# First chunk of a decoder layer: retained product, input, gate and preactivation split by feature halves

**Profiler page.** How to read it: one execution, slowest core, us unless ns; L and a number is a source line. 1 busy time by engine, 2 the same in 40 slices (tenths; PEclk the granted TensorE clock), 3 DMA queues, 4 the chain that set the end, 5 groups by cost and what they waited for, 6 DMA issues and landing times.

```text
span 166.8 us, 5729 instructions; the slowest of 8 cores (166.2 to 166.8 us)
## 1 busy us (share of the span) xinstructions
PE 152.2 (91%) x2251; PEld 119.0 (71%) x2251; DVE 126.7 (76%) x534; ACT 82.5 (49%) x299; POOL 58.9 (35%) x142
## 2 busy tenths in 40 slices
PE   0499769999999999999999999999999999999883
PEld 0396346887788979968999998769976666566441
DVE  5679585789886689999987999796765467764493
ACT  3565722866377776665444763323362433136241
POOL 3743490442355557852172843130203100000300
PEclk9999999999999999999999999999999999999999
DMA  3999980000000000000000000000000000000000
GB/s 58 269 297 364 316 302 5 2 6 0 4 0 6 4 0 4 2 4 0 4 2 4 4 0 4 31 4 2 4 4 0 6 31 4 0 6 31 0 0 31
DMA packets 3338, 7.57 MB, mean 45 GB/s; under 512 B 496, under 2 KB 1648, under 8 KB 2928
## 3 DMA queue, kind: packets, MB, share of 16 engines
q1 hardware_dynamic: 3312, 7.22, 14.0%
HBM read 6.69 MB, written 0.52 MB: 43 GB/s over the span
## 4 chain that ended last, share of the span: by engine, by line
PE 66%; DVE 22%; ACT 4%; issue 3%; DMA 2%; POOL 1%; DVEq 0%; ACTq 0%; POOLq 0%
PE ps_rec L1173 18%; PE ps_rec L1194 13%; PE ps_rec L1199 8%; PE ps_a L1252 6%; PE ps_x L1212 5%; PE ps_rec L1302 4%; DVE rec L982 3%; PE ps_gu L1344 3%; PE ps_f L1218 2%; DVE gs_hi L801 2%; DVE gs_lo L805 2%; PE ps_x L1384 2%; DMA xin<-in_x 2%; DVE pseg L962 2%; DVE st L909 1%
## 5 line engine op out<-in xcount | busy, mean ns | idle before, releaser
L1173 PE MATMUL ps_rec<-warm 128*128 128x376 f16 (+1 forms) x243 | 66.2, 347 | 0.0
L598 ACT ACTIVATE ps_ring<-ps_rec 128x8 f32<-128x8 f32 x127 | 20.6, 162 | 59.4 <-PE ps_rec L1199 56.0
L1194 PEld LDWEIGHTS ps_rec<-gs_hi,a_hi 128*128 128x128 f16 x508 | 31.6, 96 | 18.4 <-DVE gs_hi L801 15.0
L1194 PE MATMUL ps_rec<-gs_hi,a_hi 128*128 128x4 f16 x508 | 42.7, 169 | 0.9 <-DVE gs_hi L801 0.7
L1194 PE MATMUL ps_rec<-gs_hi,a_lo 128*128 128x4 f16 x508 | 41.3, 167 | 0.0
L801 DVE SCALAR_TENSOR_TENSOR gs_hi<-tau,ps_ring 128x8 f16<-128x8 f32 x127 | 21.2, 167 | 19.4 <-ACT ps_ring L598 17.8
L1194 PEld LDWEIGHTS ps_rec<-gs_hi,a_lo 128*128 128x128 f16 x508 | 32.7, 97 | 0.0
L1199 PE MATMUL ps_rec<-gs_lo,a_hi 128*128 128x4 f16 x508 | 32.8, 169 | 0.0
L805 DVE TENSOR_TENSOR_SCAN gs_lo<-ps_ring,gs_hi 128x24 f16<-128x24 f32 x127 | 26.2, 206 | 4.3
L1173 PEld LDWEIGHTS ps_rec<-warm 128*128 128x128 f16 x243 | 20.9, 97 | 8.3
L1199 PEld LDWEIGHTS ps_rec<-gs_lo,a_hi 128*128 128x128 f16 x508 | 21.3, 97 | 0.0
(11 more groups left out here) (201 smaller groups left out, 280.8 us busy)
## 6 DMA issues: line engine op xcount, KB each, us to landing
w_in<-in_gate SPq DMA_DIRECT2D x1, 1024.0 KB, 9.7
w_in<-in_up SPq DMA_DIRECT2D x1, 1024.0 KB, 12.0
w_in<-in_down SPq DMA_DIRECT2D x1, 1024.0 KB, 14.9
xin<-in_x SPq DMA_DIRECT2D x4, 128.0 KB, 10.0
cin<-in_ctx SPq DMA_DIRECT2D x1, 512.0 KB, 6.9
out<-ot SPq DMA_DIRECT2D x4, 128.0 KB, 1.7
wk<-in_wk SPq DMA_DIRECT2D x1, 256.0 KB, 4.5
wv<-in_wv SPq DMA_DIRECT2D x1, 256.0 KB, 4.9
```

Source lines behind the costliest of these rows:

```text
L598: act.activation(state, halves(ps_rec[s.p], s)[:, :, k * B:(k + 1) * B], ACT.Tanh, scale=1.0 / PRE_SCALE).then_inc(s_state, 1)
L1173: pe.matmul(spare[:, 0:w], warm[:, 0:P], warm[:, 0:w], start=not add, stop=True, skip_group_check=add)
L1194: pe.matmul(out(m), w[:, k2, m * P:(m + 1) * P], gs_hi[q][:, :, k2, 2], start=False, stop=False, skip_group_check=True)
```

**Starting point.**

| | us |
|---|---|
| time, median of 3 runs | 168.92 (168.69 to 169.03) |
| the profiled execution: its time | 168.64 |
| its span, slowest core (core 1) | 166.8 |
| its span, all cores | 166.2 to 166.8 |

**Task.**

```python
def step(carry, xs):                       # over the 128 time steps
    r, state = carry
    qt, kt, vt = xs                        # q = layernorm(x), k = v = ctx
    r = decay * r + kt * vt
    retained = (qt * r).reshape(B, D)
    inp = retained @ Wi.T + bi
    gate = jax.nn.sigmoid(inp @ Wg.T + bg)
    blended = gate * state + (1.0 - gate) * inp
    state = jnp.tanh(blended @ A.T + inp @ Bm.T)
    out = state @ Wo.T + bo
    return ((r, state), out)

x = x + attn(layernorm(x))                 # RWKV WKV scan
x = x + xattn(layernorm(x), ctx, ctx)      # the recurrence above
x = x + ffn(layernorm(x))                  # silu(gate) * up, then down
```

**Patch.** For the first chunk alone, each of the transposed norm, the input and the gate gets its two feature halves in two different PSUM banks, and each half has a semaphore count of its own. The retained product, the evacuation of the input and of the gate, and the gated input are done half by half. The projections take the source half as their outer loop (`from_half`), as does the preactivation of the first chunk, so that the four matmuls of source half 0 can start when that half is there. The counts of the later chunks are shifted by one (`by_half`), and their work is as before. VectorE has the parts of `recurrence_weights` in other places: part 0 ahead of the residual, part 1 ahead of the normalisation, part 2 behind the retained product, part 3 behind the gated input. Of the nine filler matmuls between the attention output and the gate, five are gone: four are left ahead of the transposition of the norm.

```diff
+        def by_half(s):
+            return s.c + H
+        def kept_bank(h):
+            return (ps_x, ps_f)[h][:, 0:FIRST.n]
+        def inp_bank(m):
+            return (ps_x, ps_gu[1])[m][:, 0:FIRST.n]
+        def gate_bank(m):
+            return (ps_f, ps_gu[0])[m][:, 0:FIRST.n]
...
 # ScalarE
+            def evac_inp_half(h):
+                act.wait_ge(pe_inp, h + 1)
+                act.activation(inp[FIRST.p][:, h, 0:FIRST.n], inp_bank(h), ACT.Identity, bias=cols[:, 5, h:h + 1])\
+                    .then_inc(s_inp, 1)
+            def evac_gate_half(h):
+                act.wait_ge(pe_gate, h + 1)
+                act.activation(tau[FIRST.p][:, h, 0:FIRST.n], gate_bank(h), ACT.Tanh, bias=bgh[:, h:h + 1], scale=0.5)\
+                    .then_inc(s_tau, 1)
...
-                (evac_k, SECOND), (evac_inp, FIRST), (evac_gate, FIRST),
+                (evac_k, SECOND), (evac_inp_half, 0), (evac_inp_half, 1), (evac_gate_half, 0), (evac_gate_half, 1),
...
 # VectorE
+            def retained_half(h):
+                s = FIRST
+                dve.wait_ge(pe_xn2T, h + 1)
+                dve.wait_ge(s_retr, 1)
+                dve.tensor_tensor(tokens(ret[s.p], s)[:, h], kept_bank(h).rearrange("p (t b) -> p t b", b=B),
+                                  rseg[s.set][:, h, :, 1:s.seg].rearrange("p b t -> p t b"), ALU.mult).then_inc(s_ret, 1)
+            def gated_half(h):
+                dve.wait_ge(s_tau, h + 1)
+                w = slice(0, FIRST.n)
+                dve.tensor_tensor(ginp[FIRST.p][:, h, w], tau[FIRST.p][:, h, w], inp[FIRST.p][:, h, w], ALU.mult)\
+                    .then_inc(s_ginp, 1)
...
-                (quotient, dve, FIRST), (retention, FIRST), (residual1, FIRST),
-                (stats2, FIRST), (norm2, dve, FIRST), (retained, FIRST), (recurrence_weights, 0),
-                (recurrence_weights, 1), (recurrence_weights, 2), (recurrence_weights, 3), (gated_inp, dve, FIRST),
+                (quotient, dve, FIRST), (retention, FIRST), (recurrence_weights, 0), (residual1, FIRST), (stats2,
+                FIRST), (recurrence_weights, 1), (norm2, dve, FIRST), (retained_half, 0), (retained_half, 1),
+                (recurrence_weights, 2), (gated_half, 0), (gated_half, 1), (recurrence_weights, 3),
                 (fill, 0),
...
 # TensorE
             def norm2_T(s):
                 wait(pe, s_xn[1], s.c + 1)
+                if s is FIRST:
+                    for h in range(H):
+                        pe.transpose(kept_bank(h), xn2[s.p][0:s.n, h * P:(h + 1) * P], ident[0:s.n, 0:s.n])\
+                            .then_inc(pe_xn2T, 1)
+                    return
                 transposes(ps_x, xn2[s.p], s).then_inc(pe_xn2T, 1)
+            def from_half(bank, w, src, k, done):
+                for m in range(H):
+                    last = pe.matmul(bank(m), w[:, k, m * P:(m + 1) * P], src[FIRST.p][:, k, 0:FIRST.n], start=(k == 0),
+                                     stop=(k == H - 1))
+                    if k == H - 1:
+                        last.then_inc(done, 1)
+            def inp_from(k):
+                pe.wait_ge(ld_w["wi"], 16)
+                pe.wait_ge(s_ret, k + 1)
+                from_half(inp_bank, wi, ret, k, pe_inp)
+            def gate_from(k):
+                pe.wait_ge(ld_w["wg"], 16)
+                pe.wait_ge(s_inp, k + 1)
+                from_half(gate_bank, wg, inp, k, pe_gate)
+            def first_preactivation(gated, k):
+                if gated:
+                    pe.wait_ge(s_ginp, k + 1)
+                else:
+                    pe.wait_ge(s_prep, 1)
+                w, src = ((ab, inp), (an, ginp))[gated]
+                for m in range(H):
+                    last = pe.matmul(halves(ps_rec[FIRST.p], FIRST)[:, m], w[:, k, m * P:(m + 1) * P],
+                                     src[FIRST.p][:, k, 0:FIRST.n], start=(not gated and m == 0 and k == 0), stop=False,
+                                     skip_group_check=True)
+                if gated and k == H - 1:
+                    last.then_inc(pe_rec, 1)
...
                 + [(keep_warm, 8 * WARM_N), (att_out, FIRST, 0), (att_out, FIRST, 1),
-                (keep_warm, 6 * WARM_N), (norm2_T, FIRST), (keep_warm, 2 * WARM_N), (inp_mm, FIRST, 0),
-                (inp_mm, FIRST, 1), (keep_warm, WARM_N), (gate_mm, FIRST, 0), (gate_mm, FIRST, 1),
-                (preactivation, FIRST, 0, 0), (preactivation, FIRST, 0, 1),
-                (preactivation, FIRST, 1, 0), (preactivation, FIRST, 1, 1),
+                (keep_warm, 4 * WARM_N), (norm2_T, FIRST), (inp_from, 0), (inp_from, 1), (gate_from, 0), (gate_from, 1),
+                (first_preactivation, False, 0), (first_preactivation, False, 1), (first_preactivation, True, 0),
+                (first_preactivation, True, 1),
```

More of the change, by code:

```diff
@@ L394, in gated_inp @@
         def gated_inp(eng, s):
-            wait(eng, s_tau, s.c + 1)
+            wait(eng, s_tau, by_half(s))
             w = slice(0, s.n)
@@ L669, in exp_bonus @@
                 last.then_inc(s_exp, 1)
+            def evac_inp_half(h):
[6 more added lines that the diff above has]
+                    .then_inc(s_tau, 1)
             def evac_inp(s):
-                wait(act, pe_inp, s.c + 1)
+                wait(act, pe_inp, by_half(s))
                 for h in range(H):
@@ L678, in evac_gate @@
             def evac_gate(s):
-                wait(act, pe_gate, s.c + 1)
+                wait(act, pe_gate, by_half(s))
                 for h in range(H):
@@ L816, in fill @@
                     dve.wait_ge(s_ring, 1)
-                wait(dve, s_tau, s.c + 1)
+                wait(dve, s_tau, by_half(s))
                 dve.tensor_scalar(triples(g, GROUP)[:, :, :, 1].rearrange("p b h -> p h b"),
@@ L998, in stats2 @@
                 stats(s, 1, x2[s.p][0:s.n])
+            def retained_half(h):
[9 more added lines that the diff above has]
+                    .then_inc(s_ginp, 1)
             def retained(s):
-                wait(dve, pe_xn2T, s.c + 1)
+                wait(dve, pe_xn2T, by_half(s))
                 wait(dve, s_retr, s.c + 1)
@@ L1262, in att_out @@
                     if s.c:
-                        wait(pe, s_tau, s.c)
+                        wait(pe, s_tau, by_half(CHUNKS[s.c - 1]))
                     wait(pe, s_out, s.c - 2)
@@ L1270, in norm2_T @@
                 wait(pe, s_xn[1], s.c + 1)
-                transposes(ps_x, xn2[s.p], s).then_inc(pe_xn2T, 1)
+                if s is FIRST:
[3 more added lines that the diff above has]
+                    return
+                transposes(ps_x, xn2[s.p], s).then_inc(pe_xn2T, 1)
+            def from_half(bank, w, src, k, done):
[24 more added lines that the diff above has]
+                    last.then_inc(pe_rec, 1)
             def inp_mm(s, m):
                 if m == 0:
-                    if s.c == 0:
-                        pe.wait_ge(ld_w["wi"], 16)
-                    wait(pe, s_ret, s.c + 1)
+                    wait(pe, s_ret, by_half(s))
                 last = project(ps_x, wi, ret[s.p], s, m)
@@ L1283, in gate_mm @@
                 if m == 0:
-                    if s.c == 0:
-                        pe.wait_ge(ld_w["wg"], 16)
-                    wait(pe, s_inp, s.c + 1)
+                    wait(pe, s_inp, by_half(s))
                 last = project(ps_x, wg, inp[s.p], s, m)
@@ L1294, in preactivation @@
                     if gated:
-                        wait(pe, s_ginp, s.c + 1)
-                    elif s.c == 0:
-                        pe.wait_ge(s_prep, 1)
+                        wait(pe, s_ginp, by_half(s))
                     else:
@@ L1301, in preactivation @@
                 for k in range(H):
[L1302 to L1305, removed]
+                    pe.matmul(halves(ps_rec[s.p], s)[:, m], w[:, k, m * P:(m + 1) * P], src[s.p][:, k, 0:s.n],
+                              start=(not gated and m == 0 and k == 0), stop=False, skip_group_check=True)
             def state_out(s, k):
@@ L1378, in down @@
                         pe.wait_ge(s_wq, 3 * WPIECES)
-                    wait(pe, s_tau, min(s.c + 2, LAST.c) + 1)
+                    wait(pe, s_tau, by_half(CHUNKS[min(s.c + 2, LAST.c)]))
                     if s is LAST:
```

**Predicted.** The prediction took a dependent chain across VectorE, TensorE and ScalarE, from first-chunk attention output to step 1, as the bound: -1.2 + 0.3 = -0.9 us, 168.92 to 168.0 us, range 167.4 to 168.8.

**Outcome.** The kernel now needs 0.7% more time.

| | before | changed |
|---|---|---|
| time, us, median | 168.89 (168.69 to 169.04, 6 runs) | 170.2 (169.82 to 170.53, 6 runs) |
| ratio to before, 95% interval | | 1.007 (1.0058 to 1.0081) |
| spans by core in the profiled execution, us | 166.2 to 166.8 | 165.1 to 168.1 |
| mean granted TensorE clock by core | 0.997 to 1.000 | 0.980 to 1.000 |

The kernel became slower by 0.7%, where faster was forecast. In one of the six executions of the changed kernel (170.53 us) one die ended over 1% behind the other; the ratio is that of the five others, whose median is 170.1 us. The first look goes to the cores of the changed kernel; the columns are the span of each core and its mean granted TensorE clock.

A forecast was written before the change was run, and what follows sets the result against it.

The forecast's parts named there:

- the split shortens the chain by 1.2 us: First-chunk projections: with halves, TensorE works without a break and the last preactivation matmul ends near 26.6, 1.2 us before 27.84.
- 0.3 us for the moved weight preparation: VectorE gaps around the second normalisation and ahead of the residual: recurrence-weight preparation moved there, with mutual slowing, charged 0.3 us.
- a shift of step 1 reaches the end whole: Recurrence behind the first chunk: everything is paced step by step, so the -0.9 us sum passes whole to the end.
- the clock would most likely hold: TensorE in the first-chunk projections: full clock assumed in the 168.0 us forecast, no clock term; slower given only 0.11.
- the strongest way to the other side: TensorE loses five fillers and drops to 1.2 GHz as the 32 matmuls run, giving 170.5 us; slower had chance 0.11.
- The price: 32 first-chunk matmuls at half speed: their 4 us cost 4 more, less 1.2 us and what the waits hide.

**Why the prediction was wrong.**

**The main cause.** The change made the kernel slower (170.2 us against 168.89 us, ratio 1.007) because five filler matmuls of TensorE (their results are read by nobody) went out, and without them TensorE fell to its lower clock, 1.2 GHz, on six of eight cores in the profiled execution (on six or more in every execution) while the 32 matmuls of input, gate and preactivation of the first chunk ran. The cores that fell were the slow ones: 165.1 and 165.4 us for the two that kept the clock, 166.8 to 168.1 us for the six others. Two runs show the cause from both sides. With the five fillers put back into the changed kernel all cores stayed at 0.996 to 1.000 of the full clock in all nine executions, and it took 167.98 us, ratio 0.9935 to the kernel before. With only those five taken out of the kernel before, seven of eight cores fell to a mean of 0.979 or 0.980 in the profiled execution (six or seven in the others), and it took 171.14 us, ratio 1.0122.

**That the split shortens the chain by 1.2 us, less 0.3 us for the moved weight preparation: right, and close in size.** On a core that kept its clock the stretch from the attention output to step 1 went from 10.50 to 9.37 us, -1.13 us. Cut at the start of the second normalisation (20.76 us before, 20.35 us after): the part behind it went from 28.07 - 20.76 = 7.31 to 26.30 - 20.35 = 5.95 us, -1.36 us where 1.2 was said, and the part ahead of it from 20.76 - 17.57 = 3.19 to 20.35 - 16.93 = 3.42 us, +0.23 us where 0.3 was charged. The first is larger because the 24 matmuls of gate and preactivation ran 26.08 - 23.16 = 2.92 us from start to end, where 3.07 us had been taken: back to back, eight of them start 25.02 - 24.12 = 0.90 us before the next, and not 0.97 us. Of the second, 0.16 us is on GpSimd beside VectorE: the root took 0.63 us instead of 0.56 us while VectorE prepared weights at the same time, and the addition ahead of it 0.28 us instead of 0.19 us. That the one slows the other is likely and was not tried by itself. With the fillers kept, the split kernel took 167.98 us, close to the 168.0 us forecast for it without them.

**That a shift of step 1 reaches the end whole: right.** What lies behind step 1 took 138.7 us before, and in the changed kernel 138.8 us on a core that kept its clock and 138.9 us on the slowest core, which had lost it for 7 us.

**That the clock would most likely hold: wrong, and this is the step that failed.** The sum, -1.2 + 0.3 us, has no term for the clock although five fillers go, and no reason is given for that. The prediction named the fall as the strongest way to the other side, at 170.5 us, but gave slower only 0.11. It relied on a clock of 1.00 that had been read with the fillers in place. In the kernel before TensorE was busy for 2.40 of 3.80 us ahead of the transposition, and a good part of that was fillers: six there, two behind, one ahead of the gate. With four left, the same stretch, counted from the attention output, had 1.97 of 3.80 us, the idle time ahead of the transposition grew from 1.25 to 1.91 us (0.44 us of it from the two fillers, the rest from the later norm), and nothing filled the two waits behind it. On the slowest core the stretch from the attention output to step 1 then took 12.16 us, so the fall cost 12.16 - 9.37 = 2.79 us, more than twice the gain.

That 170.5 us came out close to the 170.2 us measured is in part luck. The price was 4 us for 32 matmuls at half speed, less the gain of 1.2 us and what the waits hide; 168.92 + 4 - 1.2 is 171.7 us, so 1.2 us was put on the waits without a working, and 2.8 us of cost remain. On the slowest core the one wait that could hide any, between input and gate matmuls, shrank from 0.33 to 23.98 - 23.22 - 0.63 = 0.13 us, and the matmuls lost 3.0 us, as the last ones ran partly at full clock again.

**Why the chance should have been far higher.** The price was asked of one core, but the metric is the slowest of eight, and each can fall by itself. In one execution of the changed kernel two cores, core 2 and core 3, ran the same instructions 0.1 us apart, and one stayed at 1.00 while the other ran at 0.51 for 7 us. With two fillers back ahead of the transposition four cores of eight still fell in the profiled execution (three to six in ten executions), with the other three back behind it two of eight (two to five), and both kernels took about as long as the one before (169.19 and 168.78 us), though the cores that kept their clock ended at 165.1 to 165.7 us and 165.4 to 166.1 us, all below the 166.2 us of the fastest core before. In those two kernels the low cores have means of 0.986 to 0.990 and average 167.1 and 166.8 us, against 165.5 and 165.6 us for the others: this shorter fall leaves the slowest core about where it was before the change. The longer one, down to a mean of 0.98 and 168.0 to 168.7 us, hit at least one core in every execution of the changed kernel, and that is what made it slower.

The Trainium skill, "TensorE: Matmul & The Clock Gate", section "Part 1: The HAM clock gate", says that the gate passes all pulses or half of them according to how busy the array was lately. The stretches at 1.00 and at 0.51 on two cores agree with it. The same section says that the monitor's window runs free of the kernel's start; the different fate of two cores in step fits that, and so does the start of the kernel, where core 3 came to full pace later than core 2 (the same eight matmuls took 1.43 and 1.05 us), but no run here isolates it.

**What stays open.** That the missing fillers are the cause is shown; how little activity is too little is not. An idle stretch of 1.91 us ahead of the transposition was survived by six of eight cores when fillers stood behind it, and in the kernel before without its five fillers 1.69 us on every core went with seven fallen cores, so that stretch by itself does not decide.

**What to carry to other kernels.**

A filler matmul that lies in a wait can cost nothing (the chain took 9.14 us with the five and 9.15 us without them at full clock) and be what keeps the clock: when a chain is shortened, leave the fillers in the waits that remain, and take them out only in a run of their own. With all five kept, the same split was worth 0.65% instead of costing 0.7%. A clock of 1.00 in a profile holds for the activity as it is; for a change that thins TensorE's work ahead of a dense chain, work out the loss at half clock first, and give it a chance by the number of cores of which one alone sets the time.

**What the runs showed of the hardware that was not expected.**

- The clock fell in stretches where TensorE was never idle for 2 us (the longest gap ahead of it was 1.91 us), and stayed low on core 3 of the changed kernel while TensorE was busy for 6.57 of 7.00 us.
- In the kernel without any split the fall came with a longest gap of 1.69 us ahead of the transposition.
- At the start of the kernel a mean granted clock of 1.00 does not show the slow pace: eight fp32 matmuls of 128 columns took 1.91 us there on core 3 of the changed kernel, with 1.00 read from 8 to 10 us; at full pace eight such matmuls took 1.05 us on core 2.
- The fall is decided core by core: in one execution the mean clock was 1.000 on two cores, 0.988 to 0.990 on five and 0.980 on one, with spans of 165.1 and 165.4 us, 166.8 to 167.6 us and 168.1 us.
